# An audio tower layer on Trainium2: decay and gate projections from x and its left neighbour, on 64x64 tiles

**Profiler page.** The page is one execution under the profiler, slowest core; times in us unless marked ns, Lnnn a source line. Parts: engine busy times, 40 slices in busy tenths (PEclk is TensorE's granted clock), DMA queues, the critical chain, the costliest instruction groups (busy, mean ns, idle before and its releaser), DMA issues.

```text
span 146.3 us, 6333 instructions; the slowest of 8 cores (142.6 to 146.3 us)
## 1 busy us (share of the span) xinstructions
PE 125.8 (86%) x2904; PEld 87.4 (60%) x2904; DVE 78.5 (54%) x161; ACT 65.7 (45%) x119; POOL 44.1 (30%) x63
## 2 busy tenths in 40 slices
PE   0199997999979799879798797996999999999990
PEld 0066665463555656768687586681566556667880
DVE  0430148999699868483433444439635561543531
ACT  4101316767852586314245333348766856435100
POOL 6003040644081350500000404001608300689930
PEclk9999999999999999999999999999999999999999
DMA  4990004000040000000000000000000000000003
GB/s 94 251 304 35 0 4 124 26 4 0 4 146 7 0 7 0 4 4 4 4 4 4 4 4 0 4 4 4 2 4 4 0 0 4 4 2 4 0 4 148
DMA packets 1211, 4.52 MB, mean 31 GB/s; under 512 B 144, under 2 KB 160, under 8 KB 1056
## 3 DMA queue, kind: packets, MB, share of 16 engines
q1 hardware_dynamic: 1184, 4.11, 9.6%
HBM read 3.59 MB, written 0.52 MB: 28 GB/s over the span
## 4 chain that ended last, share of the span: by engine, by line
PE 77%; ACT 7%; DVE 6%; issue 4%; DMA 4%; SPq 0%; DVEq 0%
PE psum L773 11%; PE psum L450 10%; PE psum L760 9%; PE psum L408 7%; PE psum L474 5%; PE psum L612 4%; DMA late<-in_x 4%; PE psum L628 4%; PE psum L459 3%; PE psum L575 3%; PE psum L516 2%; PE psum L633 2%; PE psum L786 1%; PE psum L782 1%; PE psum L660 1%
## 5 line engine op out<-in xcount | busy, mean ns | idle before, releaser
L328 POOL TENSOR_TENSOR st<-st,minus_half 128x8 f32<-128x8 f32 x6 | 10.6, 1758 | 53.1 <-DVE st L1244 53.1
L364 POOL TENSOR_TENSOR kT<-kT,early 128x512 f32<-128x512 f32 x12 | 15.2, 1278 | 12.5 <-DVE early L1432 12.2
L1108 ACT ACTIVATE early<-psum,rest 128x512 f32<-128x512 f32 x24 | 15.2, 684 | 7.7 <-PE psum L760 7.4
L760 PE MATMUL psum<-staged_hats,w_up 64*64 64x512 f32 x128 | 17.4, 611 | 1.3 <-ACT early L1108 1.3
L773 PEld LDWEIGHTS psum<-rest,early 128*64 128x64 f32 x384 | 12.2, 138 | 7.0 <-issue 2.8
L1432 DVE TENSOR_TENSOR early<-psum,conv_sum_gate 128x512 f32<-128x512 f32 x14 | 9.6, 691 | 12.1 <-PE psum L773 12.1
L773 PE MATMUL psum<-rest,early 128*64 128x64 f32 x384 | 13.7, 225 | 0.0
L450 PE MATMUL psum<-late,w_step 128*64 128x248 f32 x32 | 5.2, 470 | 6.9 <-DMA late<-in_x 6.9
L1346 DVE TENSOR_TENSOR gate_rows<-psum,rest 128x512 f32<-128x512 f32 x10 | 6.9, 689 | 5.9 <-PE psum L612 5.8
L1268 DVE SCALAR_TENSOR_TENSOR early<-delta_e_neg,first,x1T_rk_og 128x512 f32<-128x512 f32 x12 | 9.1, 786 | 0.1
L1083 ACT COPY aT_XT<-psum 128x512 f32<-128x512 f32 x8 | 4.7, 586 | 9.7 <-PE psum L408 9.7
(11 more groups left out here) (202 smaller groups left out, 277.6 us busy)
## 6 DMA issues: line engine op xcount, KB each, us to landing
front<-in_front SPq DMA_DIRECT2D x1, 1154.0 KB, 10.3
late<-in_x SPq DMA_DIRECT2D x2, 512.0 KB, 6.7
rest<-in_rest SPq DMA_DIRECT2D x1, 536.0 KB, 3.6
w_up<-in_up SPq DMA_DIRECT2D x1, 512.0 KB, 3.4
out<-sq_y SPq DMA_DIRECT2D x2, 256.0 KB, 2.5
first<-in_first SPq DMA_DIRECT2D x1, 268.0 KB, 3.1
b_down<-in_b_down SPq DMA_DIRECT2D x1, 8.0 KB, 3.5
```

Source lines behind the costliest of these rows:

```text
L328: nc.gpsimd.tensor_tensor(Q[q].st[:, 1, :], Q[q].st[:, 0, :], minus_half[:], ALU.pow).then_inc(S[q]["norm_rstd"], 1)
L364: nc.gpsimd.tensor_tensor(t.acc[:], t.acc[:], t.product[:, e % 2, :], ALU.add).then_inc(S[q]["added"], 1)
L760: last = mm(bank(q, k)[dup[b], :], w_up[dup[a], e, b * HALF:(b + 1) * HALF], Q[q].xnT[dup[a], :], start=True, stop=True)
L1108: activation(Q[q].hid[e % HID_SLOTS][a], bank(q, UP_BANKS[n % len(UP_BANKS)]), ACT.Gelu, bias=b_up[:, e:e + 1]).then_inc(S[q]["act_done"], 1)
```

**Timings so far.**

- time, median of 3 (range): 148.32 us (147.77 to 148.68)
- the profiled execution: its time, its span: 148.18 us, 146.3 us
- busy: TensorE, VectorE, ScalarE, GpSimd: 125.8, 78.5, 65.7, 44.1 us
- share of the chain that ended last: TensorE, ScalarE, VectorE, DMA: 77%, 7%, 6%, 4%
- from 30 to 40 us, busy: TensorE, VectorE, ScalarE: 9.57, 8.56, 7.72 of 10 us
- from 40 to 60 us, busy: TensorE, VectorE, ScalarE: 18.09, 16.61, 10.93 of 20 us
- granted TensorE clock from 30 to 60 us, over the span: 1.00, 0.998
- "front" transfer: 1154 KB, 10.3 us from issue to landing

**Computes.**

```python
shifted = jnp.pad(x, ((0, 0), (1, 0), (0, 0)))[:, :-1]
delta = shifted - x
xr, xw, xk, xv, xa, xg = [x + delta * x_mix[i] for i in range(6)]
r = xr @ W_r
w = DECAY_SCALE * sigmoid(tanh(xw @ A_w) @ B_w + b_w)
k = xk @ W_k
v = xv @ W_v
a = sigmoid(xa @ A_a @ B_a + b_a)
g = sigmoid(xg @ A_g) @ B_g
kk = k * k_k;  kk = kk / maximum(norm(kk), 1e-12)
k = k * (1 + (a - 1) * k_a)
...  # a scan over the tokens with r, exp(w), k, v, kk, a; a norm; the bonus
return o * g @ W_o
```

**Change tried.** The decay's first projection and the removal gate's are computed as x times (1 - mix) W plus (left neighbour of x) times mix W, summed in PSUM, from weights that ScalarE scales on the chip; x is stored in columns of 63 with the left neighbour in front, so the shift is an offset. These two projections, and the key's with the decay's second, run as pairs on 64x64 tiles of TensorE. The gate's projection runs on two 64-row halves. "front" holds single copies of the weights stacked in place of block diagonals. Fills are dropped; the orders on all engines are changed; the seating of the Gelu table on ScalarE moves from after quad 0's gate to late in the experts.

```diff
-FRONT = dict(eye=P, eye64=HALF, centre=D, centre_8=D, turned=2 * D, bd=8 * P, w_g1=2 * P, w_g2=D, keep=COLS, half_ones=2, rk_col=2)
+FRONT = dict(eye=P, eye64=HALF, centre=D, centre_8=D, turned=3 * D, sq=6 * D, w_o=P, w_g1=P, w_g2=D, half_ones=2, rk_col=2)
...
+            x1 = own("x1", GROUPS, CHUNK + 1)
+            t.x1, t.x1_now, t.x1_last = x1, x1[:, :, 1:], x1[:, :, :CHUNK]
...
-            def project_w1(q):
+            def project_early(q):
+
                 if q == 0:
-                    pe.wait_ge(late_built, 4)
-                pe.wait_ge(S[q]["mixed"], MIXED["w"])
-                project(q, 0, bd[:, W_W1, :], Q[q].xm[:, M_W, :], "w1_proj")
-
-            def project_a(q):
-                pe.wait_ge(S[q]["mixed"], MIXED["a"])
-                project(q, 1, w_a[:], Q[q].xm[:, M_A, :], "a_proj")
-
-            def project_k(q):
+                    pe.wait_ge(late_built, 7)
+                pe.wait_ge(S[q]["x1_ready"], nth(q, "x1_ready"))
+                for p, src in enumerate((Q[q].x1_now, Q[q].x1_last)):
+                    for k in (1, 0):
+                        for a in range(2):
+                            b = a if k else 1 - a
+                            last = mm(filled(bank(q, k)[dup[b], :]), w_pair[dup[a], k, p, :], src[dup[a]], start=p == 0, stop=p == 1,
+                                      skip_group_check=True)
+                        if p == 1:
+                            last.then_inc(S[q][("w1_proj", "a_proj")[k]], 1)
+
+            def project_late(q):
+
                 pe.wait_ge(S[q]["mixed"], MIXED["k"])
-                project(q, 3, bd[:, W_K, :], Q[q].xm[:, M_K, :], "k_proj")
-
-            def project_w2(q):
                 pe.wait_ge(S[q]["w1_act"], nth(q, "w1_act"))
-                project(q, 0, bd[:, W_W2, :], Q[q].low_w, "w2_proj")
+                for a in range(2):
+                    last = mm(filled(bank(q, 3)[dup[a], :]), sq[dup[a], W_K, :], filled(Q[q].xm[dup[a], M_K, :]), start=True, stop=True)
+                last.then_inc(S[q]["k_proj"], 1)
+                for a in range(2):
+                    last = mm(filled(bank(q, 0)[dup[1 - a], :]), sq[dup[a], W_W2, :], filled(Q[q].low_w[dup[a], :]), start=True, stop=True)
+                last.then_inc(S[q]["w2_proj"], 1)
...
-                    mm(filled(bank(q, 1 + a)), w_g1[:, a * P:(a + 1) * P], filled(Q[q].xm[:, M_G, :]), start=True, stop=True).then_inc(S[q]["g1_proj"], 1)
+                    mm(filled(bank(q, 1 + a)), w_g1[dup[a]], filled(Q[q].xm[dup[a], M_G, :]), start=True, stop=True).then_inc(S[q]["g1_proj"], 1)
...
             norms(0)
-            keep_warm(1, 3, FILL)
             project_v(0)
-            keep_warm(1, 3, FILL // 2)
             project_g(0)
...
-                xv, dv = fm(Q[q].x1T[:]), fm(Q[q].delta[:])
-                tt(dv[:, :, :, 1:CHUNK], xv[:, :, :, 0:CHUNK - 1], xv[:, :, :, 1:CHUNK], ALU.subtract)
-                tt(dv[:, 1:NCH, :, 0], xv[:, 0:NCH - 1, :, CHUNK - 1], xv[:, 1:NCH, :, 0], ALU.subtract)
-                ts(dv[:, 0, :, 0], xv[:, 0, :, 0], -1.0, None, ALU.mult).then_inc(S[q]["delta_ready"], 1)
+                tt(filled(Q[q].delta[:]), Q[q].x1_last, Q[q].x1_now, ALU.subtract).then_inc(S[q]["delta_ready"], 1)
...
             projected_g(0, 0)
             projected_g(0, 1)
-            seat_gelu(0)
+            rise(0)
             move_g(0)
-            rise(0)
...
             gelu(1, 8)
+            seat_gelu(0)
             gelu(1, 9)
...
             token_steps(0)
-            mix(0, M_W)
-            mix(0, M_A)
+            mix(0, M_K)
```

More of the change, by code:

```diff
@@ L34 @@
 DOWN_BANK = 2
-FILL = 512
 DECAY_SCALE = -0.6065306597126334
@@ L44 @@
 NORMS = dict(ln1=1, gn=2, ln2=3)
-MIXED = dict(w=1, a=2, k=3, r=4, g=5, v=6)
+MIXED = dict(k=1, r=2, g=3, v=4)
 PER = dict(
@@ L50 @@
     norm_cent=2, norm_sq=3, norm_ss=3, norm_rstd=3, norm_done=3,
-    x1_turned=1, x1T_ready=1, delta_ready=1, mixed=6,
+    x1_turned=1, x1_ready=2, delta_ready=1, mixed=4,
     w1_proj=1, w1_act=1, w2_proj=1, w_act=1, a_proj=1, a_act=1, g1_proj=2, g1_act=2, g2_proj=1, g2_act=1, k_proj=1, k_act=1, kk_sq=1,
@@ L102, in diagonal @@
         return out
-    def either(t):
-        zero = np.zeros_like(t)
-        return np.concatenate([np.concatenate([t, zero], 0), np.concatenate([zero, t], 0)], 1)
     c = shape_constants()
@@ L114, in packed @@
     c["vec"] = twice(np.concatenate([vec, np.zeros((D, 1), vec.dtype)], 1))
[L115 to L118, removed]
+    square = [w["attn_W_r"], w["attn_W_k"], w["attn_W_v"], w["attn_B_a"], w["attn_A_w"], w["attn_B_w"]]
+    c["sq"] = np.concatenate([twice(m) for m in square], 1)
+    c["turned"] = np.concatenate([twice(w["attn_W_v"].T), twice(w["attn_W_o"].T), twice(w["attn_A_a"].T)], 1)
+    c["w_o"] = diagonal(w["attn_W_o"])
+    c["w_g1"] = twice(w["attn_A_g"])
     c["w_g2"] = w["attn_B_g"]
@@ L162, in audio_tower @@
         wconv = part(first, FIRST, "wconv", TAPS)
-        bd = part(front, FRONT, "bd", 8)
-        eye, eye64, centre, centre_8, turned, w_g1, w_g2, keep, half_ones, rk_col = (part(front, FRONT, n) for n in ("eye", "eye64", "centre", "centre_8", "turned", "w_g1", "w_g2", "keep", "half_ones", "rk_col"))
+        sq = part(front, FRONT, "sq", 6)
+        eye, eye64, centre, centre_8, turned, w_o, w_g1, w_g2, half_ones, rk_col = (part(front, FRONT, n) for n in (
+            "eye", "eye64", "centre", "centre_8", "turned", "w_o", "w_g1", "w_g2", "half_ones", "rk_col"))
         masks = part(rest, REST, "masks", 3 + LEVELS)
@@ L167, in audio_tower @@
         w_down = part(rest, REST, "w_down", EXPERTS)
-        W_R, W_K, W_V, W_A1, W_A2, W_W1, W_W2, W_O = range(8)
+        W_R, W_K, W_V, W_A2, W_W1, W_W2 = range(6)
         (B_CONV, B_W, B_A, K_K, K_A, GN_W, GN_B, GAMMA, BETA) = range(9)
@@ L174, in audio_tower @@
         w_diff, w_step = sb("w_diff", TAPS // 2, D), sb("w_step", TAPS // 2, D)
-        w_a, w_vo, vec_half, g_bias = sb("w_a", P), sb("w_vo", 2, D), sb("vec_half", 16), sb("g_bias", 1)
+        w_pair, w_vo, vec_half, vec_rest, g_bias, keep = sb("w_pair", 2, 2, D), sb("w_vo", 2, D), sb("vec_half", 16), sb("vec_rest", 16), sb("g_bias", 1), sb("keep", COLS)
         table_seat, minus_half, zeros = sb("table_seat", 2), sb("minus_half", GROUPS), sb("zeros", 2 * P)
@@ L210, in tiles @@
             t.st = own("st", 4, GROUPS)
-            t.x1T = t.rk = t.og_sum = own("x1T_rk_og", COLS)
+            x1 = own("x1", GROUPS, CHUNK + 1)
+            t.x1, t.x1_now, t.x1_last = x1, x1[:, :, 1:], x1[:, :, :CHUNK]
+            t.rk = t.og_sum = own("rk_og", COLS)
             t.delta = t.e_neg = own("delta_e_neg", COLS)
@@ L295, in _ @@
             sp.dma_start(front[:], weights["front"]).then_inc(front_loaded, 16)
-            sp.wait_ge(S[0]["x1T_ready"], nth(0, "x1T_ready"))
+            sp.wait_ge(S[0]["x1_ready"], nth(0, "x1_ready"))
             sp.dma_start(rest[:], weights["rest"]).then_inc(rest_loaded, 16)
@@ L309, in zero_padding @@
                 t = Q[q]
-                for tile in (t.delta, t.hT, t.sig_w, t.kk2, t.kT, t.aT, t.rT, t.gT):
+                for tile in (t.delta, t.hT, t.sig_w, t.kk2, t.kT, t.aT, t.rT, t.gT, t.xm[:, M_V, :]):
                     nc.gpsimd.memset(padding(tile[:]), 0.0)
+                nc.gpsimd.memset(t.x1[:, 0:2, 0:1], 0.0)
+                if q == 0:
+                    nc.gpsimd.memset(grp(keep[:])[:, :, 1:], 1.0)
+                    nc.gpsimd.memset(grp(keep[:])[:, :, 0:1], 0.0)
                 nc.gpsimd.memset(t.NA[:, :, :, 1, :], 0.0)
@@ L352, in bonus_keys @@
             def bonus_keys(q):
-                pool.wait_ge(S[q]["mixed"], MIXED["v"])
                 pool.wait_ge(S[q]["r_act"], nth(q, "r_act"))
@@ L378, in _ @@
             build_bases(1)
+            inverse_norms(1)
             bonus_keys(1)
-            inverse_norms(1)
             written_hat(1)
@@ L389, in _ @@
             add_gated(0, 2)
+            add_gated(0, 3)
+            sum_outputs(1)
             add_gated(1, 1)
-            add_gated(0, 3)
+            add_gated(1, 2)
+            add_gated(1, 3)
             add_gated(0, 4)
-            add_gated(1, 2)
             add_gated(0, 5)
-            sum_outputs(1)
-            add_gated(1, 3)
+            add_gated(0, 6)
             add_gated(1, 4)
             add_gated(1, 5)
-            add_gated(0, 6)
             add_gated(1, 6)
@@ L415, in chunk_b @@
                 return slice(c * P + b * HALF, c * P + b * HALF + HALF)
[L417 to L421, removed]
             def late_weights(q):
@@ L427, in late_weights @@
                     pe.wait_ge(front_loaded, 16)
-                    mm(bank(0, 0)[:, 0:P], bd[:, W_A1, :], bd[:, W_A2, :], start=True, stop=True)
-                    for k in range(2):
+                    pe.wait_ge(zeroed, 2)
+                    for k in range(3):
                         for a in range(2):
```

(143 more changed lines are left out.)

14 lines of the change are left out of this document (5 added, 9 removed).

**Estimate beforehand.** TensorE is busy (9.6 of 10 us) but runs what VectorE and ScalarE release; quad 0's scores about 2 us earlier plus 0.9 us of quad 1's gate projection, about 3 us in all, give 145.2 us, range 142.6 to 147.9.

**Outcome.** The kernel now needs 0.95% less time.

The changed kernel takes 146.91 us (median of 5 runs, 146.65 to 148.47) against 148.32 us before. The ratio is 0.9905, with a 95% interval of 0.9877 to 0.9932: about 1% faster, 1.4 us, where 3.1 us were forecast.

The account below looks back on a forecast made before the run.

Parts of the forecast that it names:

- the fills of 1.13 us stood where TensorE would have waited anyhow: TensorE's fill matmuls: dropping these 1.13 us was taken to gain no time, as they filled waits.
- The loss of the clock: TensorE without fills at its lower clock some 10 us from 30 us: about 6 us net, 151 us; slower chance 0.08.
- The table loads: ScalarE, ahead of quad 0's exponential: two Gelu/Exp loads go, 2.6 us, which made VectorE idle 1.01 us.
- 1.01 us of idle: VectorE's wait for ScalarE's late exponential before quad 0's scores, counted as gained in full.
- The mixes: VectorE: two mixes per quad go, 1.42 us a pair; one pair counted toward quad 0's scores.
- what the reordering gives back: Deduction from the one pair of mixes counted ahead of quad 0's scores; no size of its own given.
- The gate projection, and what comes after the scores: TensorE: gate projection's 1.90 us become about 1.0; 0.9 us counted for quad 1's, where TensorE is nearly full.
- the later reordering: Changed orders later in the kernel, counted as nothing.
- No gain up to quad 0's key norms: Early stretch: early projections still take two rounds, about 2.1 us, from about the old 24.7 us.
- The early projections: TensorE: no longer wait for a mix, but start at about the old 24.7 us, behind other moved work.
- The smaller weights: The smaller "front" weights land before they are wanted in either kernel, so no gain was counted.

**Why the prediction was wrong.**

The main cause of the small gain is TensorE's clock. Without fills (three matmuls on zeros that stood in waits of TensorE), the changed kernel runs TensorE at half its clock for some 7 to 10 us from about 32 us on, on seven of the eight cores of the profiled execution, and that gives back 2.6 to 2.9 us of a gain of 4.0 to 4.3. With the fills put back the ratio to before was 0.9727, with the same fills spread over other waits 0.9707, with the clocks of all cores at 0.997 or more in the profiled executions; without them it was 0.9905. The eighth core kept its clock without fills: from the same instruction on, it reached the first scores of quad 0 3.75 us sooner than the slowest core, and the end 4.0 us sooner.

Point by point:

- **The step that failed: "the fills of 1.13 us stood where TensorE would have waited anyhow".** As a count of time slots this holds for the kernel before: with the fills taken out of it alone, the cores that kept their clock reached the scores in the same 17.80 us. But the sum priced their removal at nothing, and it was not free. The fills were what kept the clock up, in the kernel before as well: without them it was 0.9% slower, with the clock at 0.80 on the slowest core from 34 to 38 us. The full clock of the profile before was a product of the fills, and it was read as a property of the stretch. The scores, which the forecast had about 2 us earlier, came 1.2 us later on the slowest core (19.01 us after the centring of quad 1's tokens, against 17.80).
- **The loss of the clock was named as a rival, but its way to a slower kernel had a chance of 0.08, and its net price of 6 us was too high.** The length was right: some 10 us on the slowest core. The price was taken from the 9.6 us of TensorE work that the old kernel has there. In the changed kernel the rows of TensorE from the gate projection to the scores add up to 6.0 us at full clock and 10.5 at the lower one, and the scores came 3.75 us later. So the clock took back most of the gain, but not all of it.
- **Why the changed kernel loses more by it than the old one would (2.6 against 1.3 us).** Dropping the fills is not all of it: on the slowest core the lower level lasted some 10 us here, and about 3.5 us in the old kernel without fills. The change also lengthens TensorE's wait ahead of quad 1's centring from 0.58 to 1.01 us and opens one of 0.81 us ahead of the key projection; it was busy 2.99 of 4 us from 26 to 30 us against 3.71 in the old kernel without fills. That this lighter load lengthens the fall fits the runs, but no run varied it alone.
- **The table loads: right.** In the kernel before, moving the seating of ScalarE's Gelu table and putting the exponential ahead of the gate's activation, and nothing else, brought the scores of quad 0 1.04 us earlier (1.01 us of idle were forecast to go) and the time down by 0.9%. The Trainium skill (ScalarE: Activation LUTs, "What ACT_TABLE_LOAD costs") puts a switch at about 2.66 us, a load of 1283 ns and a drain of 1380; the load is 1.28 us here too, but the trace shows the next activation 0.01 us behind it and no gap of more than 0.02 us ahead of it, so by these rows a switch costs about 1.3 us.
- **The mixes: on the path, as forecast, but counted too small.** The sum had one pair of mixes less what the reordering gives back, about 1 us; with both pairs computed again (VectorE runs both ahead of the scores), the scores came 1.78 us later on a core at full clock. Loads and mixes together were to bring the scores about 2 us earlier; at full clock they came 2.5 us earlier (15.27 us after the centring), or 2.04 us with the fills at their old place, which cost 0.5 us in this order.
- **The two terms don't add up one by one.** With either alone put back into the changed kernel with fills, little of the gain at the scores was left: 0.15 us with the table loads (17.65 us after the centring), 0.26 us with the mixes (17.54). So each is worth much only with the other gone, and that the total of about 2 us came near is in part luck. The loads, put back there, held up TensorE by 2.26 us through the gate's activation, which the forecast did not count.
- **The gate projection, and what comes after the scores: too small.** One gate projection went from 1.90 us to 1.10. From the scores to the end 1.65 us were gained on the slowest cores with the fills back (104.84 to 103.19 us), and about 2 us on the median of the eight cores (104.1 to 102.1), where 0.9 were counted. How much of it is the gate projection of quad 1, its paired rounds or the later reordering, which was counted as nothing, was not tried apart.
- **No gain up to quad 0's key norms: right in the outcome.** They start at 29.47 us on TensorE, 29.64 before. The early projections, forecast at the old 24.7 us, started 0.65 us sooner, but the key projection, now in one round with the decay's second, then waited 0.81 us for ScalarE's tanh of the first (26.00 to 26.59 us; its own mix was done at 25.36, though the row's note names VectorE). The smaller weights shortened a wait of GpSimd at the start of the span (7.3 us, 9.6 before); in neither trace does the chain that ended last pass there.

With the clock kept by fills, the gain was 4.0 to 4.3 us, 30 to 40% more than the sum of 3.1.

**What to carry to other kernels.**

A matmul on zeros in a wait can take no time and still be load-bearing: before fills are dropped, or TensorE's work in a stretch is made lighter, run the old kernel without them and look at the granted clock of every core. Put fills into waits that the trace of the new kernel shows: three of 256 columns in waits of 0.8 to 1.0 us cost nothing here, while the same fills at their old place held up the scores by 0.5 us. Read cores whose clocks differ within one execution against each other, as they price the loss with no further run. Split a large change into its parts: moving one table seat, with the exponential put forward, gave as much as the whole of it.

**What was not expected of the hardware.**

- In the changed kernel without fills the clock fell although no single wait of TensorE from 22 to 33 us was above 1.01 us; on the slowest core it was busy 2.99 of 4 us and then 2.54 of 4 before and while it fell.
- Cores that run the same instructions differ: in the same execution another core was busy 2.57 of 4 us in the same stretch and stayed at 1.00. In the five runs of the changed kernel at most two cores kept the clock, and the slowest one showed 0.965 or less each time.
- Fills in one place don't protect the next: with the fills and the table loads both back, a wait of 2.26 us some 4 us after the last fill came with the lower clock on five cores, in the same execution in which three stayed at 1.00.
